# The attentions of a two-layer mixture-of-experts kernel in a deeper batch pipeline, without fill matmuls

**Profile.** The page is one execution under the profiler, slowest core; times in us unless marked ns, Lnnn a source line. Parts: engine busy times, 40 slices in busy tenths (PEclk is TensorE's granted clock), DMA queues, the critical chain, the costliest instruction groups (busy, mean ns, idle before and its releaser), DMA issues. The chain is left out here.

```text
span 1363.9 us, 24649 instructions
## 1 busy us (share of the span) xinstructions
PE 1109.5 (81%) x7498; PEld 875.5 (64%) x7498; DVE 802.1 (59%) x2543; ACT 446.2 (33%) x1009; POOL 420.7 (31%) x530
## 2 busy tenths in 40 slices
PE   1789999999998249999963889998889229999980
PEld 1456666666666139999951666776667219999970
DVE  2655675675573436666646457575655536666655
ACT  0043334333334025555530221111221015555540
POOL 0032424433432313333321124322442223333330
PEclk9699999999999569999986999999999659999995
DMA  4233123123220011111104221222211011111116
GB/s 120 66 83 76 43 65 91 52 63 93 59 51 8 28 42 47 44 47 47 47 19 109 73 55 36 67 74 66 63 47 32 18 42 44 47 45 47 48 29 185
DMA packets 84666, 79.01 MB, mean 58 GB/s; under 512 B 17747, under 2 KB 62306, under 8 KB 84544
## 3 DMA queue, kind: packets, MB, share of 16 engines
q1 hardware_dynamic: 71680, 58.49, 17.8%
q0 software_dynamic: 8640, 16.87, 3.7%
q10 hardware_dynamic: 4224, 2.10, 0.5%
HBM read 28.57 MB, written 21.05 MB: 36 GB/s over the span
## 5 line engine op out<-in xcount | busy, mean ns | idle before, releaser
L1164 POOL DMA_INDIRECT by_token<-sb_y_out,sb_to_row x142 | 139.4, 982 | 310.4 <-DVE sb_y_out L1156 301.8
L480 PE MATMUL ps_yb<-sb_ident 128*128 128x128 f32 x896 | 121.5, 282 | 26.5 <-ACT sb_y_sum_b L651 21.8
L480 PEld LDWEIGHTS ps_yb<-sb_ident 128*128 128x128 f32 x896 | 108.1, 193 | 36.6 <-issue 21.7
L1141 DVE TENSOR_TENSOR sb_h_lo<-ps_eh,sb_h_hi 128x512 fp32r<-128x512 f32 x142 | 98.3, 692 | 50.2 <-ACT sb_h_hi L1124 50.0
L480 PE MATMUL ps_ya<-sb_ident 128*128 128x128 f32 x752 | 105.1, 284 | 9.5 <-ACT sb_y_sum_a L643 4.7
L1147 DVE SCALAR_TENSOR_TENSOR sb_h<-ps_eg,sb_up 128x512 f32<-128x512 f32 x142 | 98.2, 692 | 23.6 <-PE ps_eg L1103 5.5
L480 PEld LDWEIGHTS ps_ya<-sb_ident 128*128 128x128 f32 x752 | 93.9, 195 | 22.0 <-DVE sb_q_lo_a L728 10.9
L884 POOL DMA_INDIRECT gathered<-sb_rows_b,sb_at_row_b x64 | 62.6, 977 | 136.7 <-DVEq L825 119.6
L1110 PEld LDWEIGHTS ps_ey<-sb_w_down,sb_h_hi 128*128 128x128 f32 x568 | 87.3, 189 | 14.5 <-issue 3.4
L1091 PE MATMUL ps_eh<-sb_ident,sb_h 128*128 128x128 f32 x568 | 92.8, 286 | 2.7 <-DVE sb_h L1147 2.7
L1110 PE MATMUL ps_ey<-sb_w_down,sb_h_hi 128*128 x568 | 91.7, 284 | 2.7 <-DVE sb_y_out L1156 2.7
(11 more groups left out here) (316 smaller groups left out, 2562.1 us busy)
## 6 DMA issues: line engine op xcount, KB each, us to landing
sb_xg<-gathered SPq DMA_DIRECT2D x142, 64.5 KB, 1.9
sb_q_stack_a<-sb_q_hi_a SPq DMA_DIRECT2D x64, 128.0 KB, 2.4
sb_w_raw_a<-in_w_ffn SPq DMA_DIRECT2D x24, 256.0 KB, 2.8
sb_q_stack_a<-sb_q_lo_a SPq DMA_DIRECT2D x32, 128.0 KB, 2.4
sb_parts_b<-by_token SPq DMA_DIRECT2D x16, 256.0 KB, 3.4
sb_q_stack_b<-sb_q_hi_b SPq DMA_DIRECT2D x32, 128.0 KB, 2.4
sb_q_stack_b<-sb_q_lo_b SPq DMA_DIRECT2D x32, 128.0 KB, 2.4
sb_parts_out<-by_token SPq DMA_DIRECT2D x16, 256.0 KB, 4.8
```

The costliest lines, as they stand in the source:

```text
L480: pe.matmul(ps_y[:, 0:P], ident[:], ident[:], start=True, stop=True, skip_group_check=True)
L1141: dve.tensor_tensor(h_lo[:, k, :], ps_h[:], h_hi[:, k, :].bitcast(F32), ALU.subtract).then_inc(hl_done, 1)
L1164: pool.indirect_dma_start(by_token, bass.IndirectOffsetOnAxis(ap=to_row[:, k:k + 1], axis=0), y[:, k, :], None, bounds_check=2 * TOKENS - ...
```

**Timings so far.**

| | before |
|---|---|
| median of 3 runs | 1368.22 us (1367.37 to 1369.37) |
| the profiled execution: time, span | 1365.88 us, 1363.9 us |
| granted TensorE clock, mean | 0.919 of full |
| busy: TensorE, VectorE, ScalarE, GpSimd | 1109.5, 802.1, 446.2, 420.7 us |
| fill matmuls (line 480), busy | 105.1 us in the first attention, 121.5 us in the second |
| DMA | 84666 packets, 79.01 MB |

**Task.**

```python
x = x + attn_a(layernorm(x))     # 8 heads of 128, 2 groups of K and V, latent width 32, causal
x = x + ffn(layernorm(x))        # 8 experts, top 2, relu(x Wg) * (x Wu), then Wd, width 512
x = x + attn_b(layernorm(x))     # 2 heads of 64, rotary q and k, causal
x = x + ffn(layernorm(x))
# attention: softmax(q k^T * scale, causal) v, then wo
# ffn: scores = softmax(x Wr); the 2 best, divided by their sum, weight the experts' outputs
```

**Patch.** Both attentions get a new order and new distances between batches. The body of batch b now holds the projections of batch b+2, the maxima of b+1, the exponentials and outputs of b, the output projection and routing of b-1 and the scatter of b-2; there are twelve bodies where there were ten. The k stacks of the first attention and v of both get a third buffer. q is stacked in parts at several places of the order. `FILL` and its matmuls go. The projections that land in `ps_y` get semaphores of their own (`z_full`, `z_free`). In the second attention the scores sum three products (the product of the two low parts goes) instead of four, its q stack halves, and the low k part is read in place; the row sums come from a separate matmul by ones, are gathered into 128x8, inverted, and spread by a matmul with `spread`, as the first attention does it. The fused heads of the first attention are paired as (h, h+4). `at_row` is written after the scatters of the batch before have landed. The size of the scratch for dynamic DMA descriptors is set to 8192. The expert stages differ only in the name of a semaphore.

```diff
-            NS = 1 if A else 2
             KS = 3 * DV if A else P
             KX = KS + 1 if A else P
-            YM = 2 * DV
             YC = H * DV // P
+            HC = H // YC
+            PVS = H // 2 if A else H
+            PROBS = 3 if A else 2
+            KBUF = 3 if A else 2
             KR = 1 if A else 2
             QR = 2
             KP = G * DV
-            KSTACK = (3 if A else 2) * G
-            QSTACK = 3 if A else 4
-            QSEMS = 4 if A else H
             PREP = 1 + QR + KR
+            Z_PREPS = [h for h in range(1, PREP) if h % 2 == 0]
+            STACKS = 4 if A else 2
+            QSTACK, KSTACK = (3, 6) if A else (2, 4)
...
-                v = T("v", [P, 2, TPB * G, DV if A else 2 * DV])
-                ones_c = T("ones_c", [P, DV]) if A else None
+                v, ones_c = T("v", [P, 3, TPB * G, DV]), T("ones_c", [P, DV])
...
-                q_hi, q_lo = T("q_hi", [P, 2 if A else 1, SEQ], F32R), T("q_lo", [P, 2 if A else 1, SEQ], F32R)
-                k_hi, k_lo = T("k_hi", [P, SEQ], F32R), T("k_lo", [P, SEQ], F32R)
-                q_stack = T("q_stack", [P, 2, H * NS, SEQ], F32R)
-                k_stack = T("k_stack", [P, 2, G, SEQ], F32R)
+                QT = 2 if A else 1
+                q_hi, q_lo = T("q_hi", [P, QT, SEQ], F32R), T("q_lo", [P, QT, SEQ], F32R)
+                k_hi = T("k_hi", [P, SEQ], F32R)
+                k_lo = T("k_lo", [P, 1 if A else 2, SEQ], F32R)
+                q_stack = T("q_stack", [P, 2, H, SEQ], F32R)
+                k_stack = T("k_stack", [P, KBUF, G, SEQ], F32R)
...
-                    ORDER = (("stats", 0), ("norm", 0), ("rows", 1), ("prep", 0), ("exp", 0), ("prep", 1), ("exp", 1),
-                             ("prep", 2), ("prep", 3), ("bcast", 1), ("stack", 0), ("v", 0), ("scale", 1), ("exp", 2),
-                             ("fin", 0), ("pv", 0), ("stats", 1), ("exp", 3), ("norm", 1), ("r_norm", 0), ("max", 0),
-                             ("pv", 1), ("sums", 0), ("exp", 4), ("route", 0), ("max", 1), ("recip", 0), ("rows", 0),
-                             ("exp", 5), ("route", 1), ("max", 2), ("choose", 0), ("pv", 2), ("max", 3), ("choose", 1),
-                             ("exp", 6), ("bcast", 0), ("scale", 0), ("max", 4), ("exp", 7), ("route", 2), ("scatter", 0),
-                             ("max", 5), ("pv", 3), ("sums", 1), ("scatter", 1), ("max", 6), ("scatter", 2), ("max", 7),
-                             ("recip", 1), ("scatter", 3), ("max_t", 0), ("free", 0))
+                    ORDER = (("stats", 0), ("norm", 0), ("rows", 1), ("raw", 0), ("max", 0), ("exp", 0), ("scatter", 0),
+                             ("prep", 0), ("exp", 1), ("max", 1), ("bcast", 1), ("scale", 1), ("scatter", 1), ("prep", 1),
+                             ("fin", 0), ("exp", 2), ("pv", 0), ("prep", 2), ("max", 2), ("stats", 1), ("scatter", 2),
+                             ("exp", 3), ("prep", 3), ("raw", 1), ("k_stack", 0), ("stack", 0), ("max", 3), ("v", 0),
+                             ("scatter", 3), ("free", 0), ("pv", 1), ("sums", 0), ("stack", 1), ("r_norm", 0), ("exp", 4),
+                             ("norm", 1), ("route", 0), ("max", 4), ("recip", 0), ("exp", 5), ("rows", 0), ("route", 1),
+                             ("max", 5), ("choose", 0), ("raw", 2), ("stack", 2), ("pv", 2), ("exp", 6), ("choose", 1),
+                             ("max", 6), ("bcast", 0), ("scale", 0), ("exp", 7), ("max", 7), ("stack", 3), ("route", 2),
+                             ("max_t", 0), ("pv", 3), ("sums", 1), ("recip", 1))
                 else:
-                    ORDER = (("add", 0), ("stats", 0), ("norm", 0), ("prep", 0), ("exp", 0), ("scale", 0),
-                             ("add", 1), ("prep", 1), ("prep", 2), ("fin", 0), ("exp", 1), ("prep", 3), ("prep", 4),
-                             ("v", 0), ("stack", 0), ("pv", 0), ("stats", 1), ("r_norm", 0), ("pv", 1), ("norm", 1),
-                             ("route", 0), ("route", 1), ("choose", 0), ("choose", 1), ("max", 0), ("route", 2),
-                             ("max", 1), ("scatter", 0), ("scatter", 1), ("scatter", 2), ("scatter", 3), ("free", 0),
-                             ("max_t", 0))
-                if A:
-                    FILL = {("prep", 0): 4, ("exp", 0): 6, ("bcast", 1): 7, ("v", 0): 4, ("pv", 1): 6, ("route", 0): 2,
-                            ("route", 1): 3, ("pv", 2): 3, ("bcast", 0): 2, ("route", 2): 4, ("max", 5): 3, ("pv", 3): 2,
-                            ("max_t", 0): 5}
-                else:
-                    FILL = {("prep", 0): 5, ("exp", 0): 3, ("prep", 1): 2, ("fin", 0): 3, ("prep", 3): 2, ("pv", 0): 4,
-                            ("pv", 1): 7, ("route", 0): 5, ("route", 1): 4, ("max", 0): 8, ("route", 2): 4, ("max", 1): 6,
-                            ("max_t", 0): 9}
...
+                    ORDER = (("parts", 0), ("add", 0), ("stats", 0), ("norm", 0), ("rows", 0), ("exp", 0), ("scatter", 0),
+                             ("max", 0), ("exp", 1), ("add", 1), ("scatter", 1), ("max", 1), ("prep", 0), ("bcast", 0),
+                             ("scale", 0), ("prep", 1), ("prep", 2), ("scatter", 2), ("fin", 0), ("pv", 0), ("stats", 1),
+                             ("max_t", 0), ("scatter", 3), ("free", 0), ("prep", 3), ("r_norm", 0), ("prep", 4), ("v", 0),
+                             ("k_stack", 0), ("stack", 0), ("stack", 1), ("route", 0), ("pv", 1), ("sums", 0), ("norm", 1),
+                             ("route", 1), ("choose", 0), ("choose", 1), ("recip", 0), ("route", 2))
+                LAG = dict(prep=2, raw=2, k_stack=2, stack=2, v=2, max=1, max_t=1, exp=0, pv=0, sums=0, recip=0, fin=-1,
+                           r_norm=-1, route=-1, choose=-1, scatter=-2, free=-2, parts=4)
+                BODIES = range(-2, BATCH + 2)
+
+                def lag(s):
+                    what, h = s
+                    if what in ("rows", "bcast", "scale"):
+                        return -1 if h == YC - 1 else 0
+                    return 3 if what in ("norm", "add") else LAG[what]
+
+                def order(b):
+
                     def takes_part(s):
+                        if s[0] in ("stats", "norm", "add") and s[1] == 0:
+                            return b == -2
+                        if s[0] == "parts":
+                            return b == -2 or b + 4 < BATCH
+                        if s[0] == "stats":
+                            return b <= BATCH
+                        return 0 <= b + lag(s) < BATCH
+                    return [s for s in ORDER if takes_part(s)]
...
-                    def fill(s):
-
-                        earlier = steps[:steps.index(s)]
-                        preps = [t for t in earlier if t[0] == "prep" and bank_of(t) is ps_y]
-                        pvs = PVS * min(b, BATCH) + sum(t[0] == "pv" for t in earlier) if part >= START else 0
-                        if preps:
-                            pe.wait_ge(m_free, free + at[preps[-1]][1] + 1)
-                        wait(pe, y_free, pvs)
-                        for _ in range(FILL[s]):
-                            pe.matmul(ps_y[:, 0:P], ident[:], ident[:], start=True, stop=True, skip_group_check=True)
...
-                                for a in range(NS):
-                                    pe.matmul(ps_s[bank][:, col:col + (qt + 1) * P], q_stack[0:KS, pn, h * NS + a, bass.ts(qt, P)],
-                                              k_stack[0:KS, pn, g, 0:(qt + 1) * P], start=(a == 0), stop=(a == NS - 1))
+                                out = ps_s[bank][:, col:col + (qt + 1) * P]
+                                pe.matmul(out, q_stack[0:KS, n % 2, h, bass.ts(qt, P)],
+                                          k_stack[0:KS, n % KBUF, group(h), 0:(qt + 1) * P], start=True, stop=A)
+                                if not A:
+                                    pe.matmul(out, q_stack[low, n % 2, h, bass.ts(qt, P)], k_lo[low, n % 2, 0:(qt + 1) * P],
+                                              start=False, stop=True)
...
-                                for a in range(NS):
-                                    mm = pe.matmul(dst, k_stack[0:KX, pb, g, bass.ts(kt, P)],
-                                                   q_stack[0:KX, pb, h * NS + a, kt * P:SEQ], start=(a == 0), stop=A)
+                                mm = pe.matmul(dst, k_stack[0:KX, b % KBUF, group(h), bass.ts(kt, P)],
+                                               q_stack[0:KX, b % 2, h, kt * P:SEQ], start=True, stop=A)
                                 if not A:
-                                    mm = pe.matmul(dst, select[:, bass.ts(h, P)], neg_max[:, pb, kt * P:SEQ],
+                                    pe.matmul(dst, k_lo[low, b % 2, bass.ts(kt, P)], q_stack[low, b % 2, h, kt * P:SEQ],
+                                              start=False, stop=False)
+                                    mm = pe.matmul(dst, select[:, bass.ts(h, P)], neg_max[:, b % 2, kt * P:SEQ],
```

(155 more changed lines are left out.)

384 lines of the change are left out of this document (156 added, 228 removed).

**Effect.** Change in run time: +12.6%.

| | before | after |
|---|---|---|
| median | 1368.80 us | 1541.03 us |
| ratio after / before | | 1.1259, 95% interval 1.1222 to 1.1297 |
| span of the profiled execution | 1363.9 us | 1537.1 us |
| granted TensorE clock, mean | 0.919 | 0.764 |
| TensorE busy | 1109.5 us | 1153.7 us |

The changed kernel is 172 us slower. All fills are gone, 226.6 us of busy time, and yet TensorE is busy longer than before: what is left has become longer.

A forecast was written before the change was run, and what follows sets the result against it. The fuller of TensorE and VectorE was taken as floor, 31.5 and about 24 to 26 us a batch; with 40 and 32 us taken, 1368 - 106 saved + 12 for extra bodies = 1274 us, range 1210 to 1350.

The forecast's parts named there:

- The fills can go: Both attentions: identity matmuls that fill TensorE, 13.1 and 15.2 us a batch, are all taken out; some only cover waits.
- TensorE's own work: Both attentions: TensorE's busy time without fills, put at 31.5 us a batch in the first and 19.6 in the second.
- The three-term scores: Second attention: scores summing three products were to leave TensorE's time about as it is and save transfers.
- The new order leaves fewer waits: Both attentions: spreading one batch's chain over more bodies was to leave fewer waits behind the fills; no separate size given.
- A batch takes 40 and 32 us: Time per batch taken for the first and second attention, above the floor; 54 and 52 us saved over eight batches.
- VectorE's relief: Second attention: full-width reciprocals leave VectorE, busy 26.4 us a batch before; floor there about 24 to 26 us.
- The extra body: One more body ahead of each attention's first exponentials, put at 6 us each, 12 in all.
- The way to the other side: Without fills, gaps bring half of the attentions to clock 0.53; work 47 and 29 us, kernel about 1415 us; slower 0.15.

**Why the prediction was wrong.**

It forecast 1274 us (1210 to 1350); the kernel took 1541, 172 us more than before. Main cause: in the two attentions TensorE's own work (its busy time without the fills) grew by 232 us, from 247.1 to 328.4 and from 148.2 to 299.3, as its granted clock fell from 1.00 to 0.78 and from 0.99 to 0.62 and the second attention's scores ran partly over 64 rows. That is more than the 212 us of fills given back there, and TensorE's idle time grew by 123 us on top.

Of the parts of the change the new order costs most. With the fills alone left out, the kernel before went from 1374.5 to 1392.3 us, 18 more. The changed kernel with all score products over 128 rows, also without fills, took 1488.4: 96 us more for the new order and what comes with it. With the 64 rows it takes 1541.0: 53 us for them. With fills in both kernels the order costs 93 us at full height and 108 with 64 rows.

One pair of score tiles in the second attention (exp and max of one head) went from 5.1 to 11.4 us. It takes 5.1 us at full clock with 128 rows, 6.9 at full clock with 64, 8.9 at the low clock with 128. So of the 6.3 us the rows are 1.8 to 2.5 and the clock 3.8 to 4.5, depending on which is counted first.

- The fills can go, and their 13.1 and 15.2 us a batch are given back. Wrong. With the fills left out of the kernel before and nothing else changed, the first attention grew by 39 us, at a clock of 0.79 for 1.00; the second shrank by 13, at 0.72, for 113 us of fills. The fills were no dead weight in the first attention: they kept the clock at full speed. Put back into the changed kernel they gave it 11 us.
- TensorE's own work is 31.5 and 19.6 us a batch. This is the step that failed. Both were taken at full clock and with the old forms of matmul. Measured after the change, TensorE was busy 328.4 / 8 = 41.0 and 299.3 / 8 = 37.4 us a batch, without one fill. The excess, 9.5 and 17.8 us, makes 8 x 27.3 = 218 of the 267 us by which the forecast missed. In the second attention 12 us of it are matmuls that spread the inverted row sums, which the sum left out.
- "The three-term scores leave TensorE's time about as it is." Wrong. Columns and number are the same, but 128, 64 and 2 rows alternate. Put alone into the kernel before, the matmuls over 64 rows cost 3.5% (1422.0 us). Given back all 128 rows, the changed kernel took 1488.4 us for 1541.0.
- The new order leaves fewer waits. Not borne out. With no fills in either, TensorE idled 73 and 52 us in the two attentions in the old order, 91 and 81 in the new (91 and 84 with all score products over 128 rows). In the second attention of the changed kernel it waited 4 us at a time for the choice of experts, the negated maxima and v, 57 us between 870 and 1200 us. In the old order scores lie between these steps; in the new one exp and max of both heads stand in one run of 23 us. With fills over most waits again the second attention took as long as without (385.5 us for 380.2).
- A batch takes 40 and 32 us, that is with 8.5 and 12.4 us for waits, 20.9 in all: measured 11.4 and 10.1, 21.5 in all. The size was right, but by luck, as it stood on waits becoming fewer.
- VectorE's relief came (149.6 for 176.0 us in the second attention) and was worth nothing: VectorE was far from full, and TensorE waited for single results of it, the choice of experts and the negated maxima.
- The extra body was put at 6 us for each attention; the stretches that hold them grew by 14 and 17 us.
- The way to the other side was named, the clock, and priced too low, at 1415 us: it had half of the attentions at the low level. At means of 0.78 and 0.62 it is 44% and 76%. Its own terms, 47 and 29 us of work with the 8.5 and 12.4 us of waits, would have made it about 1470. And it had the clock fall in gaps; it also fell inside dense runs of scores.

What stays open: with fills and 128 rows the changed kernel takes 1467.1 us, 93 us more than before. Its second attention is still 33 us longer, at a clock of 0.89, the first 46 us, at 0.92. Between the two profiled executions, 101 us apart, TensorE's own work in the attentions is 51, its idle time 25, the fills 4 and the stretches with the extra bodies 22. But no run took away a wait of the new order or gave it the full clock throughout, so that how much of the 93 us is its waits, its clock and its added matmuls is not shown. The first attention varied by 12 us between executions of the same code.

**What to carry to other kernels.**

Before taking TensorE's own work as a floor, ask at which clock it will run once the filler is gone, and price it from a stretch with such gaps, not from a full one. Count a matmul by its rows too: one over half of the partitions saves nothing, and set between full ones it costs. Take the fills out of the kernel as it is first: one run shows what they hold up, and it is the kernel that a new order without fills has to be compared with.

**What the runs showed of the hardware that was not expected.**

- The granted clock can fall while the profile shows TensorE busy all the time: from 1.00 (2.4 GHz) to 0.50 (1.2 GHz) about 4 us into a run of scores over 128, 64 and 2 rows. With 128 in place of 64 rows, and the same fills, the mean of that attention was 0.89 for 0.77; the clock still fell in each batch's run, in one of them about 8 us in.
- A matmul over 64 rows between ones over 128 costs time at either level. At the low clock one of 512 columns over 64 rows starts 0.71 us after the one over 128 rows ahead of it, where another over 128 rows starts 0.57 us after it. At full clock the pair of exp and max takes 6.9 us with half height for 5.1. From 128 to 2 rows nothing was paid (0.56 us), from 2 back to 128 rows 0.15 us.
- Whether fills bring the clock back depended on what stood around them. 32 records of fill in one piece, behind a gap of 1.3 us, began with the clock falling to 0.50 and ended with it at 1.00. Groups of 12 records between scores over 64 rows stayed at 0.50, at 2.9 us a group for 1.6, and the kernel with them took 1555.6 us at best, for 1529.9.
